# Split output chunks in the last three blocks of a state-space decoder layer

**Profile.** One profiled execution on the slowest core, in us unless ns is written; L12 is line 12 of the kernel. 1 busy time (PEld: TensorE's weight loads), 2 busy tenths in 40 slices (PEclk: granted clock), 3 DMA queues, 4 the chain that ended last, 5 costly groups with the idle time before them and its releaser, 6 DMA issues.

```text
span 329.2 us, 4351 instructions; the slowest of 8 cores (325.8 to 329.2 us)
## 1 busy us (share of the span) xinstructions
PE 303.7 (92%) x1489; PEld 227.5 (69%) x1489; DVE 241.8 (73%) x437; ACT 198.5 (60%) x315; POOL 67.6 (21%) x70
## 2 busy tenths in 40 slices
PE   6899695999997999999999999999999979989895
PEld 6444464777866676668677786776777568979774
DVE  2567196889598779598989976989975737488831
ACT  4353888677867482969667687775543826543310
POOL 6300201031305020234142050332234200000020
PEclk9799687999997999999999999999999999999999
DMA  7945999355749386727396692865955349500000
GB/s 184 322 136 175 337 333 333 150 176 206 246 175 334 139 280 233 273 112 266 120 318 210 243 346 92 321 193 223 348 198 190 99 164 365 174 2 0 0 2 33
DMA packets 11414, 66.26 MB, mean 201 GB/s; under 512 B 1760, under 2 KB 2528, under 8 KB 4608
## 3 DMA queue, kind: packets, MB, share of 16 engines
q1 hardware_dynamic: 11392, 65.98, 57.6%
HBM read 65.58 MB, written 0.39 MB: 200 GB/s over the span
## 4 chain that ended last, share of the span: by engine, by line
PE 72%; DVE 10%; ACT 8%; issue 6%; DMA 2%; SPq 1%; POOL 0%; DVEq 0%; ACTq 0%
PE project L905 24%; PE out_sum L905 15%; PE project L911 8%; PE transposed L878 8%; PE mixed L979 6%; DVE low L300 3%; ACT high L453 2%; PE decay_logs L1104 2%; DMA al<-a_log_dram 2%; DVE bc L728 2%; PE decay_logs L969 2%; PE project L1129 2%; PE decay_logs L970 2%; DVE conv L728 1%; PE out_sum L911 1%
## 5 line engine op out<-in xcount | busy, mean ns | idle before, releaser
L300 DVE TENSOR_TENSOR low<-ring,high 128x2048 fp32r<-128x2048 f32 (+1 forms) x41 | 89.6, 2207 | 8.5 <-PE project L911 5.9
L453 ACT ACTIVATE high<-ring 128x2048 fp32r<-128x2048 f32 (+1 forms) x36 | 65.8, 1834 | 1.3 <-DMA ring<-w_in_dram 1.3
L905 PE MATMUL project<-high,xh 128*128 128x512 f32 (+1 forms) x148 | 61.7, 417 | 0.7 <-ACT xh L453 0.7
L905 PE MATMUL project<-low,xh 128*128 128x512 f32 (+1 forms) x148 | 58.5, 395 | 0.0
L905 PE MATMUL out_sum<-ring,gm 128*128 128x512 f32 x128 | 57.7, 593 | 0.0
L422 POOL TENSOR_TENSOR xch<-hsT,dtT 128x512 f32<-128x512 f32 x16 | 16.7, 1044 | 168.5 <-ACT hsT L453 168.5
L728 DVE SCALAR_TENSOR_TENSOR conv<-transposed,cw,conv 128x127 f32<-128x127 f32 (+2 forms) x192 | 50.5, 338 | 0.6 <-ACT conv L495 0.6
L905 PEld LDWEIGHTS out_sum<-ring,gm 128*128 128x128 f32 x128 | 23.4, 190 | 23.4 <-issue 23.0
L911 PE MATMUL project<-high,xl 128*128 128x512 f32 (+1 forms) x148 | 39.2, 387 | 0.0
L495 ACT ACTIVATE conv<-transposed,cb,cw 128x128 f32<-128x128 f32 x64 | 24.1, 460 | 15.5 <-PE transposed L878 15.5
L905 PEld LDWEIGHTS project<-high,xh 128*128 128x128 f32 x148 | 28.9, 196 | 5.8 <-ACT xh L453 1.2
(11 more groups left out here) (153 smaller groups left out, 411.0 us busy)
## 6 DMA issues: line engine op xcount, KB each, us to landing
ring<-w_in_dram SPq DMA_DIRECT2D x36, 1024.0 KB, 10.8
ring<-w_out_dram SPq DMA_DIRECT2D x16, 1024.0 KB, 8.7
ring<-wq_dram SPq DMA_DIRECT2D x4, 768.0 KB, 6.4
ring<-wo_dram SPq DMA_DIRECT2D x4, 768.0 KB, 8.9
ring<-w_ffn_dram SPq DMA_DIRECT2D x1, 1024.0 KB, 6.2
ring<-wk_dram SPq DMA_DIRECT2D x1, 768.0 KB, 5.4
ring<-wv_dram SPq DMA_DIRECT2D x1, 768.0 KB, 5.3
ring<-lora_dram SPq DMA_DIRECT2D x1, 512.0 KB, 5.8
```

The lines of the kernel that those rows point to most:

```text
L300: subtract(lo, raw, hi.bitcast(F32), ALU.subtract).then_inc(s_low, 1)
L453: nc.scalar.activation(dst, src, ACT.Copy, **kw).then_inc(done, 1)
L905: ins = mm(dst, x, w, start=start and k == 0, stop=stop and not lows and k == len(terms) - 1)
```

**Starting point.**

| | before |
|---|---|
| time, median of 3 runs | 333.17 us (333.15 to 347.89) |
| time of the profiled execution | 330.9 us |
| its span, slowest core | 329.2 us (cores: 325.8 to 329.2) |
| TensorE (PE) busy | 303.7 us, 92% |
| VectorE (DVE) busy | 241.8 us, 73% |
| ScalarE (ACT) busy | 198.5 us, 60% |
| chain that ended last, by engine | PE 72%, DVE 10%, ACT 8%, issue 6% |

**Reference program.**

```python
y = Y.reshape(b, s, INTER)                      # INTER = 8192
g = y * jax.nn.silu(gate)
gg = g.reshape(b, s, G, INTER // G)             # G = 8
var = jnp.mean(gg * gg, axis=-1, keepdims=True)
gg = gg * jax.lax.rsqrt(var + EPS)
out = gg.reshape(b, s, INTER) * norm_w
return jnp.einsum('bsi,oi->bso', out, out_proj_w)
```

**Modification.** Output chunks 13, 14 and 15 join the list of split chunks, so they take `high` and `low` buffers in turn with the others. The weighted g of these blocks gets a high part (`gh`, ScalarE) and a low part (`gl`, VectorE), and their products have twelve matmuls on split operands in place of four plain ones.

```diff
+SPLIT_OUT = 13
+SPLIT = {"hs": "act", "out": "act", "gate": "act", "B": "act", ...}
+SPLITS = [c for c in CHUNKS if c[0] in SPLIT and (c[0] != "out" or c[1] >= SPLIT_OUT) and c not in START + [("gate", 0), ("hs", 1), ("hs", 2)]]
...
+            def g_high(t):
+                act.wait_ge(s_gm, t + 1)
+                if t > SPLIT_OUT:
+                    act.wait_ge(s_used, done("out", t - 1))
+                copy(gh[:, :, :], gm[:, :, :], s_gh)
...
                 if t < NB - 1:
                     take("out", t)
+                if t > SPLIT_OUT:
+                    g_high(t - 1)
                 if t == NB - 2:
                     act.wait_ge(s_cinT, 1)
                     copy(ch[:, :, :], tiles(T1[:, :]), s_ch2)
...
+            g_high(NB - 1)
             take("wq", 0)
...
             def g_weighted(t):
                 dve.wait_ge(s_gT, t + 1)
-                if t:
+                if t > SPLIT_OUT:
+                    dve.wait_ge(s_gl, t - SPLIT_OUT)
+                elif t:
                     dve.wait_ge(s_used, done("out", t - 1))
...
+            def g_low(t):
+                dve.wait_ge(s_gh, t - SPLIT_OUT + 1)
+                if t > SPLIT_OUT:
+                    dve.wait_ge(s_used, done("out", t - 1))
+                tt(gl[:, :, :], gm[:, :, :], gh[:, :, :].bitcast(F32), ALU.subtract).then_inc(s_gl, 1)
...
                 if t and t % BPG == 0:
                     group_variance(t // BPG - 1)
+                if t > SPLIT_OUT:
+                    g_low(t - 1)
                 take_l("gate", t + 1)
...
             g_weighted(NB - 1)
             group_variance(NG - 1)
+            g_low(NB - 1)
             take_l("wq", 0)
             take_l("wv", 0)
             group_add(NG - 1)
...
             def out_product(t):
-                pe.wait_ge(s_gm, t + 1)
+                split = t >= SPLIT_OUT
+                if split:
+                    pe.wait_ge(s_gh, t - SPLIT_OUT + 1)
+                else:
+                    pe.wait_ge(s_gm, t + 1)
                 if t % BPG == 0 and t:
                     pe.wait_ge(s_res, t // BPG)
-                product(OUT[:, :], gm, None, None, ("out", t), D, s_used,
-                        start=t % BPG == 0, stop=t % BPG == BPG - 1)
+                product(OUT[:, :], gm, gh, gl, ("out", t), D, s_used, start=t % BPG == 0, stop=t % BPG == BPG - 1,
+                        x_low=(s_gl, t - SPLIT_OUT + 1) if split else None)
```

More of the change, by code:

```diff
@@ L83 @@
 PROJECT, UNITS, CHUNKS = schedule()
-SPLIT = {"hs": "act", "gate": "act", "B": "act", "C": "act", "wk": "act", "wv": "act", "wq": "act", "wo": "vector", "ffn": "vector"}
-SPLITS = [c for c in CHUNKS if c[0] in SPLIT and c not in START + [("gate", 0), ("hs", 1), ("hs", 2)]]
+SPLIT_OUT = 13
+SPLIT = {"hs": "act", "out": "act", "gate": "act", "B": "act", "C": "act", "wk": "act", "wv": "act", "wq": "act", "wo": "vector", "ffn": "vector"}
+SPLITS = [c for c in CHUNKS if c[0] in SPLIT and (c[0] != "out" or c[1] >= SPLIT_OUT) and c not in START + [("gate", 0), ("hs", 1), ("hs", 2)]]
 def high_done(kind, i):
@@ L204, in decoder_layer @@
                 cl = sb3("cl", [128, KT, S], F32R)
+                gh = sb3("gh", [128, CPT, S], F32R)
+                gl = sb3("gl", [128, CPT, S], F32R)
                 kq = sb3("kq", [128, 2, XW])
@@ L243, in decoder_layer @@
         s_y, s_y1, s_g, s_ss = sem("y_product"), sem("y_added"), sem("gated"), sem("squares")
-        s_gT, s_gm = sem("g_transposed"), sem("g_weighted")
+        s_gT, s_gm, s_gh, s_gl = sem("g_transposed"), sem("g_weighted"), sem("g_high"), sem("g_low")
         s_gs, s_gv, s_gr, s_res = sem("group_squares"), sem("group_variance"), sem("group_root"), sem("residual_added")
```

**Predicted.** The prediction took TensorE to bound the kernel where the change acts. Its terms, 5.4 - 0.7 + 1.7 = +6.4 us, with handovers about +6.8, gave 340.0 us, 336.5 to 343.5 in 8 of 10 cases.

**Effect.** New time over old: 1.0285, so slower.

The changed kernel takes 342.78 us (median of 4 runs, 341.5 to 343.5). Against the kernel before the ratio is 1.0285, with a 95% interval of 1.0226 to 1.0343, so 2.85% of 333.17 us, or about 9.5 us, is lost.

A forecast was written before the change was run, and what follows sets the result against it.

The forecast's parts named there:

- A split chunk of output costs TensorE 0.68 us less than a plain one: Output chunks on TensorE: split 2.81 us against plain 3.49; three would give back 2.0 us if parts were ready.
- ScalarE's new roundings put off the context's high part, and with it gate 15's low part by 2.6 us: Block 14: context's high part moves from 243.69 to about 246.2 us, gate 15's low part from 245.72 to about 248.3.
- Two low parts do not fit into 2.46 us of VectorE's idle time, and the weighted g 14 comes 4.7 us late: VectorE, block 14: two low parts of 2.29 us each move weighted g from 252.46 to about 257.2; TensorE waits.
- Output chunk 15 starts 5.4 us later, and this holds all delays up to there: End of the output chunks: context's key copy, and chunk 15 behind it, come about 5.4 us later, all earlier delays included.
- The high parts of wq and wv, behind that of g 15, hold up the key copy and chunk 15: ScalarE at the end: g 15 is rounded before wq and wv, delaying key copy and chunk 15; within the 5.4 us.
- The low part of wv stands between chunk 15 and the residual add and costs 1.7 us: VectorE makes wv's low part after chunk 15, whose buffer it shares, and ahead of the residual add: 1.7 us more.
- Nothing behind gives any of it back: Behind the residual add: the prediction saw nothing that takes the loss of about 6.8 us back.

The follow-up runs named there:

- the three repairs: Changed kernel with 512-column low parts of output chunks 14 and 15, wv's low part in its own buffer, wq and wv high parts before g 15's; final sum at 89.01 us.

**Why the prediction was right in direction and too small.**

The forecast was 340.0 us, 6.8 us lost, in a range of 336.5 to 343.5. Measured were 342.78 us and a ratio of 1.0285, so about 9.5 us lost. The time lies inside the range, but the sum had no term for the clock. The main cause of the loss: the added roundings stand, in the order of ScalarE's and VectorE's programs, ahead of what TensorE needs next, so TensorE waits, and in those waits its clock halves. The stretch from VectorE's last conv taps, ahead of which the change has next to no work, to the final sum of the layer shows it: it took 98.37 us with the change and 88.23 before. With a quarter of the low parts of chunks 14 and 15, a separate buffer for wv's low part, and wq and wv rounded ahead of g 15, it took 89.01 us, although the three split products and all roundings of g were still in that kernel. With all the added work left in, and TensorE's two longest waits filled with transposes of the identity, it took 95.52 to 95.61 us on the four cores whose clock then never fell. So about 7.3 of the 10.1 us are waits, less what the shorter products gave, near the 6.8 forecast, and about 2.8 are the clock.

- *A split chunk of output costs TensorE 0.68 us less than a plain one.* Right. Chunk 15 took 2.78 us (1.85 + 0.93), where plain chunks took 3.49 us.
- *ScalarE's new roundings put off the context's high part, and with it gate 15's low part by 2.6 us.* Right in mechanism; from the last conv taps gate 15's low part came at 10.45 instead of 8.19 us, 2.26 later.
- *Two low parts do not fit into 2.46 us of VectorE's idle time, and the weighted g 14 comes 4.7 us late.* Right in mechanism: 4.97 us late, with no idle left ahead of it. That the size is so near is partly luck: the two low parts took 5.33 us and not 2 x 2.29, and the 2.26 us above were 0.3 less than forecast. With only a quarter of those low parts made, the weighted g 14 came 3.50 us earlier.
- *Output chunk 15 starts 5.4 us later, and this holds all delays up to there.* This is the step that failed: it started 8.8 us later from the last conv taps (272.00 less 239.37, against 261.39 less 237.53). The sum counted the waits of TensorE but priced its products as if the clock held. After 2.07 us of idling the granted clock stood at 0.50, and output chunk 14 took 5.49 us instead of 2.8. Keeping TensorE busy in that wait with transposes of the identity brought the weighted g 15 forward by 2.56 us, which is most of the missing 3.4. Of the other 0.8, 0.3 are the lateness of the weighted g 14 beyond its forecast; the rest was not taken apart.
- *The high parts of wq and wv, behind that of g 15, hold up the key copy and chunk 15.* Right: with these two ahead of g 15 the last residual add of the mixer came 2.08 us earlier, and the kernel took 340.77 us.
- *The low part of wv stands between chunk 15 and the residual add and costs 1.7 us.* Right as a place in the chain: with a buffer of its own the add came 1.65 us earlier. But the time hardly moved, 342.43 us, because the clock then fell in the product behind the norm, which took 3.62 us instead of 2.35.
- *Nothing behind gives any of it back.* Right, and a little is added: from the last residual add to the final sum four cores take 60.8 to 60.9 us, as before, and the other four 61.5, as their clock falls once more behind chunk 15.

With the measured start of chunk 15 the sum would have been 8.8 - 0.7 + 1.7 = 9.8 us up to the residual add, and 9.78 were measured. The error is one term, 5.4 for 8.8, three quarters of it the clock.

What stays open: 0.78 us remained with the three repairs, although three shorter products should have brought about 2 us. Two waits of TensorE were still there, 0.92 us for g 13's high part ahead of chunk 13 and 0.66 us for the low part of gate 15; how the rest splits was not measured.

**What to carry to other kernels.**

When a change gives work to an engine with idle time, look for the place of that work in the engine's program, and not at its share of busy time: here ScalarE at 60% and VectorE at 73% held up a TensorE at 92%. Price a wait of TensorE together with what the clock does behind it; here the clock took about 2.8 of 10.1 us lost, more than the 2 us that the shorter products could give. A chunk that joins a rotation of buffers changes whom every later chunk waits for, so follow the rotation a few places past the change.

**What the runs showed of the hardware that was not expected.**

The fall of the clock moves. Filling TensorE's 2.07 us wait ahead of chunk 14 sent it to chunk 15, and with a quicker residual add it came at the product behind the norm. With both long waits filled it left chunks 14 and 15 and the stretch shortened by its price, 2.47 us; only when the operands came in time, with all three repairs, did the clock stay at 1.00 on all eight cores. Cores of one execution differ in it: with only a quarter of the low parts of chunks 14 and 15 made, the clock fell at chunk 15 and at the product behind it on seven cores and on the eighth not at all, which was 2.3 us sooner at the final sum. The Trainium skill, "TensorE: Matmul & The Clock Gate", section "What's actually happening", has it that "the default state is throttled, and activity releases the throttle"; the trace agrees, with 0.50 through 5.4 us of work at chunk 14 and 1.00 behind it. One repair alone can therefore show next to no gain in the time although its term in the chain is real: the filled wait brought the weighted g 15 forward by 2.56 us and the separate buffer the residual add by 1.65 us, and the kernels took 343.38 and 342.43 us against 342.78.
